# A group's values made behind the step's scores, their split in the same step, and ScalarE with two exponentials first

## The chip, the cores and the metric

The kernel runs on one core of one Trainium2 chip. Its time is the device time in microseconds (us) of the whole launch. The engines are TensorE (PE), VectorE (DVE), ScalarE (ACT), GpSimd (POOL) and SyncE (SP). Each runs its own instructions in order, and they wait for each other only at semaphores.

## What is computed

For 16 batches of 256 tokens with 128 features, a layer norm is followed by causal attention (16 heads of 64) and a small gated feed-forward, and both are added to the input. All is float32.

```python
xn = _layernorm(x, axis=-1)
qkv = jnp.einsum('bse,ehd->bshd', xn, qkv_w) + qkv_b          # q, k, v
logits = jnp.einsum('bqhd,bkhd->bhqk', q, k) / sqrt(64)       # causal mask, softmax
attn = jnp.einsum('bhqk,bkhd->bqhd', probs, v)
att_out = jnp.einsum('bqhd,hde->bqe', attn, out_w) + out_b
r = sigmoid(xr @ W_r.T); k = xk @ W_k.T                       # xr, xk: mixes of xn and the token before
x = x + att_out + r * (relu(k)**2 @ W_v.T)
```

## The kernel before, in words

A batch is worked in four steps (`t` = 0 to 3), and a step handles one group of four heads. The work of a group is spread over four steps, so a step of the program works on several groups at once: it makes the scores of its own group `s`, turns (transposes) the probabilities of group `s-1`, makes the values (probabilities by v) of group `s-2`, and adds the output product of group `s-3`. The middle 14 batches are a loop over `turn`; the last step of the last batch is written out in `drain`.

Each engine has a `step_work` that lists its part of a step by hand, and that order is all the scheduling there is. Waits are counts on semaphores (`exp_done`, `turned`, `pv_done`, `attnT_split`, and so on).

- PE in a step: scores of two pairs of heads (L492) into the four banks `ps_head0` to `ps_head3`; side work 0 and 1 (L424, projections into the banks `ps_side0` and `ps_side1`); the output product (`out_work`, L424 into `ps_out`); side work 2; the turning of four heads (L506) into the same `ps_head` banks; side work 3; and the values (`pv_work`, L547) into `ps_attn`.
- Side work follows the table `JOBS`: step 0 has qk, qk, v, v; step 1 qk, qk, qk and the feed-forward's mix; step 2 qk, v, v and the turning of the next batch's xn (`xT`); step 3 qk, qk and the feed-forward's value product. Jobs 0 and 2 use `ps_side0`, 1 and 3 use `ps_side1`, and each waits until the one before it in its bank was read (mostly by ACT: L640 for qk, L646 for v).
- DVE in a step: masks the four heads and takes their maxima (`top_head`, L741, with `neg_top`), splits the attention result (`split_attn`, L770: `attnT_lo`), inverts sums (L751), normalises heads 0 and 2 (L758), and copies the turned heads 0, 2 and 3 from the banks (`copy_head`, L767). In step 3 it begins with `split_x` (L819), which waits for ACT's `xnT_hi`.
- ACT in a step: `attn_hi` (L680, `ps_attn` to `attnT_hi`), then the exponentials (L664, two instructions a head) and the reads of side work by turns, the copy of head 1 (L674) among them.
- POOL normalises heads 1 and 3 and does small parts; SP issues the transfers.

Scores can start only when the four copies of turned heads of the step before are made, since they write the same banks. Turning needs the maxima of the step's own scores to be taken.

Of the kernel before, what the change touches and what calls it, by code (L numbers as in the profile page):

```python
# [128 lines left out]
def build(nc, x, xT, qkv_w, qkv_b, out_w, out_b, w_r, w_k, w_v, mu_r, mu_k, outT):  # L129
    with ExitStack() as ctx:  # L130
# [61 lines left out]
        ps_attn = bank("ps_attn")  # L192
        ps_out = bank("ps_out")
        ps_side = [bank("ps_side0"), bank("ps_side1")]
# [217 lines left out]
        def _(pe):  # L412
# [149 lines left out]
            def step_work(s):  # L562
                if s.batch():
                    for j in range(PAIRS_PER):
                        score_pair(s, j)
                side_work(s, 0)
                side_work(s, 1)
                out_work(s)
                v_bias_work(s, 0)
                side_work(s, 2)  # L570
                v_bias_work(s, 1)
                for k in range(GROUP):
                    turn_head(s, k)
                side_work(s, 3)
                if s.number() == -2:
                    products_of_zeros(WARM_UP[1])
                pv_work(s)

            def drain(s, s1, s2, s3):

# [36 lines left out]
        @block.scalar  # L617
        def _(act):
            act.dma_start(bias[:], qkv_b).then_inc(bias_in, 16)
            act.dma_start(mu[:, 0:1], mu_r).then_inc(mu_in, 16)  # L620
            act.dma_start(mu[:, 1:2], mu_k).then_inc(mu_in, 16)
            act.dma_start(bo[:], out_b).then_inc(bo_in, 16)

            def upper_weights(c):
                heads = CHUNKS[c]
                act.wait_ge(qkv_w_in[c], 16)
                for n, w in enumerate((wq, wk, wv)):
                    act.copy(w[0][:, heads, :], wqkv[:, heads, n * D:(n + 1) * D]).then_inc(hi_ready[c], 1)

            def side_work(s, i):  # L630
                if not s.has_job(i):
                    return
                kind, *what = JOBS[s.t][i]
                out = ps_side[i % 2]
                if kind != "mix_v" and not (kind == "v" and s.number() == 0):
                    wait(act, side_done[kind], s.job(i))
                if kind == "qk":
                    p = what[0]
                    for n, cols in enumerate((slice(0, TOKENS), slice(TOKENS, 2 * TOKENS))):
                        last = act.activation(qk[:, p, cols], out[:, cols], ACT.Identity, bias=bias[:, n, p:p + 1])  # L640
                    last.then_inc(qk_ready, 1)
                elif kind == "v" and s.number() != 0:
                    half, b = what[0] // QB, what[0] % QB

                    wait(act, pv_done, s.count(STEPS, 2 * (half + 1) - STEPS))
                    act.copy(v[:, b, half * V_COLS:(half + 1) * V_COLS], out[:]).then_inc(v_ready, 1)  # L646
                elif kind == "xT":
                    if not s.first_input():
                        wait(act, mix_done, s.count(1, 1))
                        wait(act, xnT_split, s.count(1, 1))  # L650
                        act.copy(xnT[:, 1:], out[:, 0:TOKENS]).then_inc(xnT_done, 1)
                    act.copy(xnT_hi[:], out[:, 0:TOKENS]).then_inc(xnT_hi_done, 1)
                elif kind == "mix_rk":
                    wait(act, gated_done, s.count(1, 0))
                    act.activation(r_tanh[:], out[:, 0:TOKENS], ACT.Tanh, scale=0.5)
                    act.activation(k_relu[:], out[:, TOKENS:2 * TOKENS],
                                   ACT.Relu).then_inc(relu_done, 1)

            def exp_head(s, k):
                if s.batch():  # L660
                    wait(act, masked_done, s.heads(k))
                    wait(act, turned, s.back(2).heads(k))
                    for b, cols in enumerate(BLOCK_COLS):
                        last = act.activation(probs[:, s.t % 2, k, cols], scores[:, k, cols], ACT.Exp,  # L664
                                              bias=neg_top[:, k, b:b + 1], scale=-1.0,
                                              accum_out=total[:, k, b:b + 1])
                    last.then_inc(exp_done, 1)

            def copy_head(s, k):
                u = s.back(1)  # L670
                if u.batch():
                    wait(act, turned, u.heads(k))
                    wait(act, pv_done, u.back(2).groups())
                    act.copy(probsT[:, u.t % 2, k, :], ps_head[k][:, 0:CAUSAL]).then_inc(probsT_act, 1)  # L674

            def attn_hi(s):
                u = s.back(3)
                if u.batch():
                    wait(act, pv_done, u.groups())
                    act.copy(attnT_hi[:, u.slot(), :], ps_attn[:]).then_inc(attnT_hi_done, 1)  # L680

            def step_work(s):
                attn_hi(s)
                exp_head(s, 0)
                if s.number() == -1:
                    act.wait_ge(bias_in, 16)
                side_work(s, 0)
                if s.number() == 0:

                    side_work(s, 1)  # L690
                    exp_head(s, 1)
                else:
                    exp_head(s, 1)
                    side_work(s, 1)
                exp_head(s, 2)
                side_work(s, 2)
                copy_head(s, 1)
                exp_head(s, 3)
                side_work(s, 3)
                if s.number() in (START, -2):  # L700
                    upper_weights(0 if s.number() == START else 1)

            def drain(s, s1, s2, s3):
                u, u1, u2 = s.back(2), s.back(1), s
                attn_hi(s)
                exp_head(s, 0)
                exp_head(s, 1)
                exp_head(s, 2)
                copy_head(s, 1)
                exp_head(s, 3)  # L710
                act.wait_ge(pv_done, u.groups())
                act.copy(attnT_hi[:, u.slot(), :], ps_side[1][:]).then_inc(attnT_hi_done, 1)
                attn_hi(s2)
                for k in (1, 3):
                    act.wait_ge(turned, u2.heads(k))
                    act.wait_ge(pv_done, u.groups())
                    act.copy(probsT[:, u2.t % 2, k, :], ps_head[k][:, 0:CAUSAL]).then_inc(probsT_act, 1)
                for j in range(PAIRS_PER):
                    cols = slice(j * TOKENS, (j + 1) * TOKENS)
                    act.wait_ge(pv_done, u1.groups() + j + 1)  # L720
                    act.copy(attnT_hi[:, u2.slot(), cols], last_attn[j][:, 0:TOKENS]).then_inc(attnT_hi_done, 1)

            run(act, step_work, drain)

        @block.vector
        def _(dve):
# [43 lines left out]
                dve.tensor_tensor(attnT_lo[:, u.slot(), cols], out, attnT_hi[:, u.slot(), cols].bitcast(F32),  # L770
                                  ALU.subtract).then_inc(attnT_split, 1)

            def split_attn(s, out=ps_attn[:]):
                u = s.back(3)
                if u.batch():
                    wait(dve, attnT_hi_done, u.groups())
                    attn_lo(u, out, slice(0, PAIRS_PER * TOKENS))
# [64 lines left out]
            def step_work(s):  # L842
# [2 lines left out]
                top_head(s, 0)  # L845
                invert_head(u, 3)
                top_head(s, 1)
                split_attn(s)
                top_head(s, 2)
                top_head(s, 3)  # L850
                mix_work(s)
                invert_head(s, 0)
                norm_head(s, 0)
# [22 lines left out]
            def drain(s, s1, s2, s3):  # L876
                u, u1, u2 = s.back(2), s.back(1), s
                invert_head(u1, 3)
                for k in range(GROUP):
                    top_head(s, k)  # L880
                split_attn(s)
                invert_head(s, 0)
                invert_head(s, 1)
                copy_head(s, 0)
                copy_head(s, 2)
                copy_head(s, 3)
                invert_head(s, 2)
                invert_head(s, 3)
                norm_head(s, 0)
                norm_head(s, 2)  # L890
                split_attn(s1, ps_side[1][:])
                copy_head(s1, 0)
                copy_head(s1, 2)
                split_attn(s2)
                late_work(s)
                for j in range(PAIRS_PER):
                    dve.wait_ge(attnT_hi_done, u1.groups() + j + 1)
                    attn_lo(u2, last_attn[j][:, 0:TOKENS], slice(j * TOKENS, (j + 1) * TOKENS))
                mix_work(s1)
                late_work(s3)  # L900
# [26 lines left out]
```

## Time and profile before

| what | value |
|---|---|
| median of 3 runs | 506.26 us (506.24 to 506.29) |
| profiled execution | 506.1 us |
| its span, first to last instruction | 504.3 us |
| mean granted TensorE clock | 1.000 |
| busy: PE, DVE, ACT, POOL | 99%, 86%, 86%, 45% |

The span is what the profile shows; the time of the execution has 1.8 us around it. A busy share is the union of an engine's instructions over the span. PE's end times are modelled, so its start times say more than its busy share; PEld is its loading of weights, which overlaps the products. The chain that ended last is followed back from the last instruction through whatever each step waited for.

### The profile page before, as it was taken

Reading aid. Unit: us, or ns where it says so; the run is one execution under the profiler, and the core shown is the slowest. Engines: PE = TensorE matmul, PEld = TensorE weight load, DVE = VectorE, ACT = ScalarE, POOL = GpSimd, SP = SyncE. Lnnn points to the kernel's source line nnn. Section 1 sums busy time; section 2 is a strip of 40 time slices with the busy share of each in tenths; the row PEclk is TensorE's granted clock in tenths of the full one; section 3 lists DMA queues with packets and bytes.
Section 4 is the critical chain, followed back from the end, with each engine's and each line's share of the span. In section 5 each row is a group of like instructions: output and inputs, shape, how many; then the busy total and the mean of one; then the engine's idle time right before and its main releaser. Section 6 shows DMA issues by size and latency. Waiting matters only on the chain.

```text
span 504.3 us, 16411 instructions
## 1 busy us (share of the span) xinstructions
PE 498.5 (99%) x4377; PEld 429.4 (85%) x4377; DVE 433.0 (86%) x2266; ACT 432.2 (86%) x1542; POOL 227.5 (45%) x420
## 2 busy tenths in 40 slices
PE   8999999999999999999999999999999999999997
PEld 7878888888888888888888888888888888888886
DVE  5998898898888888898888988988888988988876
ACT  5898898898898988988988988988989889889884
POOL 5774435354453444425444353544524444254441
DMA  6000000101001010010100001010010100100000
GB/s 213 14 2 2 23 10 0 31 0 31 0 0 31 0 31 0 0 31 0 31 0 21 10 0 31 0 31 0 0 31 0 31 0 0 31 0 21 3 22 12
DMA packets 11599, 8.78 MB, mean 17 GB/s; under 512 B 1472, under 2 KB 11072, under 8 KB 11584
## 3 DMA queue, kind: packets, MB, share of 16 engines
q1 hardware_dynamic: 11008, 8.59, 5.6%
q8 instruction: 7, 0.11, 0.1%
q10 hardware_dynamic: 576, 0.01, 0.1%
q14 instruction: 8, 0.07, 0.0%
HBM read 6.50 MB, written 2.10 MB: 17 GB/s over the span
## 4 chain that ended last, share of the span: by engine, by line
PE 96%; DVE 2%; issue 1%; ACT 1%; DMA 0%; POOL 0%; DVEq 0%; ACTq 0%; POOLq 0%
PE ps_side L424 32%; PE ps_head L492 19%; PE ps_attn L547 18%; PE ps_head L506 17%; PE ps_out L424 9%; PE ps_side L441 1%; DMA x_in<-x 0%; PE ps_side L547 0%; ACT qk L640 0%; DVE scores L741 0%; DVE probsT L767 0%; DVE xn L827 0%; DVE probs L758 0%; PE ps_out L537 0%; ACT probs L664 0%
## 5 line engine op out<-in xcount | busy, mean ns | idle before, releaser
L664 ACT ACTIVATE probs<-scores,neg_top 128x128 f32<-128x128 f32 (+1 forms) x512 | 229.5, 453 | 60.5 <-DVE neg_top L741 60.5
L352 POOL TENSOR_TENSOR probs<-probs,inv_total 128x128 f32<-128x128 f32 (+1 forms) x256 | 124.3, 506 | 232.0 <-DVE inv_total L751 232.0
L741 DVE CUSTOM_DVE_ANT_0 scores<-ps_head,mask 128x128 f32<-128x128 f32 (+1 forms) x512 | 156.9, 353 | 33.0 <-issue 32.9
L640 ACT ACTIVATE qk<-ps_side,bias 128x256 f32<-128x256 f32 x256 | 104.6, 460 | 0.7 <-PE ps_side L424 0.7
L767 DVE COPY probsT<-ps_head 128x384 f32<-128x384 f32 x191 | 97.0, 547 | 7.4 <-PE ps_head L506 4.0
L492 PE MATMUL ps_head<-qk 64*128 64x256 f32 (+1 forms) x1024 | 101.1, 337 | 0.6 <-ACT probsT L674 0.3
L664 ACT ACTIVATION_READ_ACCUMULATOR probs<-scores,neg_top 128x1 f32 x512 | 100.0, 195 | 0.0
L492 PEld LDWEIGHTS ps_head<-qk 64*128 64x128 f32 x1024 | 83.3, 187 | 17.6 <-issue 10.8
L547 PE MATMUL ps_attn<-probsT,v 128*64 128x256 f32 x992 | 94.3, 332 | 0.1
L506 PE MATMUL ps_head<-ident,probs 128*128 128x128 f32 x768 | 94.3, 273 | 0.0
L506 PEld LDWEIGHTS ps_head<-ident,probs 128*128 128x128 f32 x768 | 86.6, 141 | 4.5 <-issue 0.2
L547 PEld LDWEIGHTS ps_attn<-probsT,v 128*64 128x64 f32 x992 | 61.4, 136 | 30.9 <-DVE probsT L767 5.7
L758 DVE TENSOR_SCALAR probs<-probs,inv_total 128x128 f32<-128x128 f32 (+1 forms) x256 | 77.0, 343 | 2.9
L424 PE MATMUL ps_side<-xnT_hi,wq_hi 128*128 128x256 f32 x128 | 42.6, 333 | 0.6 <-ACT qk L640 0.5
L741 DVE DVE_READ_ACCUMULATOR2_ANT neg_top<- 128x1 f32 x512 | 42.6, 83 | 0.0
L770 DVE TENSOR_TENSOR attnT_lo<-ps_attn,attnT_hi 128x512 fp32r<-128x512 f32 x62 | 42.5, 686 | 0.0
L751 DVE RECIPROCAL inv_total<-total 128x2 f32<-128x2 f32 x256 | 40.0, 156 | 0.2 <-ACT probs L664 0.2
L680 ACT CAST attnT_hi<-ps_attn 128x512 fp32r<-128x512 f32 x62 | 36.9, 595 | 1.3 <-PE ps_attn L547 1.1
L424 PE MATMUL ps_out<-attnT_hi,wo_hi 128*128 128x256 f32 x128 | 37.9, 296 | 0.0
L424 PE MATMUL ps_side<-xnT_lo,wk_hi 128*128 128x256 f32 x128 | 36.0, 281 | 0.0
L424 PE MATMUL ps_side<-xnT_lo,wq_hi 128*128 128x256 f32 x128 | 36.0, 281 | 0.0
L424 PE MATMUL ps_out<-attnT_hi,wo_lo 128*128 128x256 f32 x128 | 36.0, 281 | 0.0
(115 smaller groups left out, 861.1 us busy)
## 6 DMA issues: line engine op xcount, KB each, us to landing
x_in<-x SPq DMA_DIRECT2D x16, 128.0 KB, 2.1
x_res<-xT SPq DMA_DIRECT2D x16, 128.0 KB, 2.2
outT<-y SPq DMA_DIRECT2D x16, 128.0 KB, 1.8
wqkv<-qkv_w SPq DMA_DIRECT2D x4, 384.0 KB, 6.0
wo<-out_w SPq DMA_DIRECT2D x1, 512.0 KB, 8.6
mix_wr<-w_r SPq DMA_DIRECT2D x1, 64.0 KB, 7.0
mix_wk<-w_k SPq DMA_DIRECT2D x1, 64.0 KB, 6.4
mix_wv<-w_v SPq DMA_DIRECT2D x1, 64.0 KB, 6.1
```

The costliest lines, as they stand in the source:

```text
L352: last = pool.tensor_tensor(block_probs, block_probs, inv_total[:, k, b:b + 1].to_broadcast([P, width]), ALU.mult)
L424: mm = pe.matmul(out, weights[a], acts[b], start=first and n == 0, stop=last and n == len(parts) - 1)
L492: mm = pe.matmul(ps_head[2 * j + n][:, cols], qk[at, pair, b * P:(b + 1) * P], qk[at, pair, TOKENS:TOKENS + (b + 1) * P], start=True, stop ...
L506: mm = pe.transpose(ps_head[k][:, cols], probs[:, u.t % 2, k, cols], ident[:])
L547: mm = pe.matmul(out[at, queries], v[:, b, h * D:(h + 1) * D], probsT[:, u.t % 2, 2 * j + n, cols], start=(b == 0), stop=(b == QB - 1))
L640: last = act.activation(qk[:, p, cols], out[:, cols], ACT.Identity, bias=bias[:, n, p:p + 1])
L664: last = act.activation(probs[:, s.t % 2, k, cols], scores[:, k, cols], ACT.Exp, bias=neg_top[:, k, b:b + 1], scale=-1.0, accum_out=total[ ...
L741: last = dve.tensor_tensor_reduce(scores[:, k, cols], ps_head[k][:, cols], mask[:, cols], -D ** -0.5, HIGHEST, ALU.add, ALU.min, neg_top[: ...
L751: dve.reciprocal(inv_total[:, k, :], total[:, k, :]).then_inc(inv_done, 1)
L758: last = dve.tensor_scalar(block_probs, block_probs, inv_total[:, k, b:b + 1], None, ALU.mult)
L767: dve.tensor_copy(probsT[:, u.t % 2, k, :], ps_head[k][:, 0:CAUSAL]).then_inc(probsT_dve, 1)
L770: dve.tensor_tensor(attnT_lo[:, u.slot(), cols], out, attnT_hi[:, u.slot(), cols].bitcast(F32), ALU.subtract).then_inc(attnT_split, 1)
```

## The change

On PE, `pv_work` moves from the end of a step to the place behind the scores. On ACT, `attn_hi` handles the group whose values were made in this same step, and stands behind the exponentials of heads 0 and 1; side work 0 comes behind it, then the exponential of head 2, then side work 1. On DVE, `split_attn` handles the same group and stands behind all four maxima. The drain is adapted.

```diff
@@ PE @@
                 if s.batch():
                     for j in range(PAIRS_PER):
                         score_pair(s, j)
+                pv_work(s)
                 side_work(s, 0)
                 side_work(s, 1)
                 out_work(s)
...
                 side_work(s, 3)
                 if s.number() == -2:
                     products_of_zeros(WARM_UP[1])
-                pv_work(s)
@@ ACT @@
-            def attn_hi(s):
-                u = s.back(3)
+            def attn_hi(u):
...
             def step_work(s):
-                attn_hi(s)
                 exp_head(s, 0)
                 if s.number() == -1:
                     act.wait_ge(bias_in, 16)
-                side_work(s, 0)
                 if s.number() == 0:
 
+                    side_work(s, 0)
                     side_work(s, 1)
                     exp_head(s, 1)
+                    exp_head(s, 2)
                 else:
                     exp_head(s, 1)
+                    attn_hi(s.back(2))
+                    side_work(s, 0)
+                    exp_head(s, 2)
                     side_work(s, 1)
-                exp_head(s, 2)
                 side_work(s, 2)
                 copy_head(s, 1)
                 exp_head(s, 3)
@@ DVE @@
-            def split_attn(s, out=ps_attn[:]):
-                u = s.back(3)
+            def split_attn(u, out=ps_attn[:]):
...
                 top_head(s, 1)
-                split_attn(s)
                 top_head(s, 2)
                 top_head(s, 3)
+                split_attn(s.back(2))
                 mix_work(s)
```

How it stands in the program is shown for two engines, with the waits that an instruction carries in brackets. First PE in the loop, from the end of step 0 to the scores of step 1 (L424 are side products, L547 values, L492 scores). Before:

```order
L424 MATMUL ps_side<-wv_hi,xnT_hi 128x512 [waits xnT_split,qk_ready]
L424 MATMUL ps_side<-wv_lo,xnT_hi 128x512
L424 MATMUL ps_side<-wv_hi,xnT_lo 128x512
L547 MATMUL ps_attn<-probsT,v 64x256 [waits v_ready,attnT_split,probsT_act,probsT_dve]
L547 MATMUL ps_attn<-probsT,v 64x256
L547 MATMUL ps_attn<-probsT,v 64x128 x2
L547 MATMUL ps_attn<-probsT,v 64x256 x2
L547 MATMUL ps_attn<-probsT,v 64x128 x2
L265 REGISTER_ALU [waits qk_ready]
L492 MATMUL ps_head<-qk 128x256 [waits probsT_act,probsT_dve]
```

After, from the first scores of pair 1 in step 0 to the first side product:

```order
L492 MATMUL ps_head<-qk 128x256 [waits probsT_dve]
L492 MATMUL ps_head<-qk 128x256
L492 MATMUL ps_head<-qk 128x128 x2
L265 REGISTER_ALU [waits v_ready,probsT_act,probsT_dve]
L547 MATMUL ps_attn<-probsT,v 64x256 [waits attnT_split]
L547 MATMUL ps_attn<-probsT,v 64x256
L547 MATMUL ps_attn<-probsT,v 64x128 x2
L547 MATMUL ps_attn<-probsT,v 64x256 x2
L547 MATMUL ps_attn<-probsT,v 64x128 x2
L265 REGISTER_ALU [waits gated_done]
L424 MATMUL ps_side<-xnT_hi,wq_hi 128x256 [waits xnT_split]
```

The values left the place ahead of the scores, and stand between the scores and the first side product of the same step. The wait for the copies (`probsT_act`, `probsT_dve`) came with them.

Then ACT in the loop, from the start of step 1 to its second exponential and conversion (L680 and L679 are `attn_hi`, L664 an exponential, L640 the reading of qk). Before:

```order
L680 CAST attnT_hi<-ps_attn 128x512 [waits pv_done]
L265 REGISTER_ALU
L265 REGISTER_ALU [waits masked_done]
L664 ACTIVATE probs,total<-scores,neg_top 128x128 [waits turned]
L664 ACTIVATE probs,total<-scores,neg_top 128x256
L265 REGISTER_ALU
L640 ACTIVATE qk<-ps_side,bias 128x256 [waits side_qk_done]
L640 ACTIVATE qk<-ps_side,bias 128x256
L265 REGISTER_ALU
L664 ACTIVATE probs,total<-scores,neg_top 128x128 [waits turned,masked_done]
L664 ACTIVATE probs,total<-scores,neg_top 128x256
```

After:

```order
L664 ACTIVATE probs,total<-scores,neg_top 128x128 [waits turned]
L664 ACTIVATE probs,total<-scores,neg_top 128x256
L265 REGISTER_ALU
L664 ACTIVATE probs,total<-scores,neg_top 128x128 [waits turned,masked_done]
L664 ACTIVATE probs,total<-scores,neg_top 128x256
L679 CAST attnT_hi<-ps_attn 128x512 [waits pv_done]
L265 REGISTER_ALU
L640 ACTIVATE qk<-ps_side,bias 128x256 [waits side_qk_done]
L640 ACTIVATE qk<-ps_side,bias 128x256
L265 REGISTER_ALU
```

`attn_hi` went from ahead of the first exponential to behind the second, and the first reading of qk from behind the first exponential to behind `attn_hi`.

## Rows read from the trace of the kernel before

**Rows 1.** The page: span, busy time of each engine, and the last chain's shares.
```profile
span 504.3 us, 16411 instructions
...
PE 498.5 (99%) x4377; PEld 429.4 (85%) x4377; DVE 433.0 (86%) x2266; ACT 432.2 (86%) x1542; POOL 227.5 (45%) x420
...
PE 96%; DVE 2%; issue 1%; ACT 1%; DMA 0%; POOL 0%; DVEq 0%; ACTq 0%; POOLq 0%
```

**Rows 2.** The chain that ended last, in time: start us, length us, what.
```profile
244.58 1.51 PE ps_head L492 x16
...
247.70 0.71 PE ps_out L424 x6
...
248.76 1.31 PE ps_head L506 x12
250.07 1.45 PE ps_attn L547 x16
251.53 1.51 PE ps_head L492 x16
...
254.65 0.88 PE ps_out L424 x6
...
275.18 0.85 PE ps_head L492 x7
```

**Rows 3.** Waits: engine and line waited for, us in total, times, longest us.
```profile
ACT probs L664 <- DVE neg_top L741: 60.5, 64, 1.2
...
PEld ps_out L424 <- DVE attnT_lo L770: 2.7, 16, 0.2
```

**Rows 4.** PE, instructions in time, step 3 and the scores of step 0: start, length in us.
```profile
244.51 1.58 PE L492 MATMUL ps_head<-qk 64*128 64x256 f32 x16
...
248.24 0.28 PE L424 MATMUL ps_side<-k_act_hi,mix_w_hi 128*128 128x256 f32 x1
...
248.60 1.47 PE L506 MATMUL ps_head<-ident,probs 128*128 128x128 f32 x12
250.00 1.52 PE L547 MATMUL ps_attn<-probsT,v 128*64 128x256 f32 x16
251.46 1.58 PE L492 MATMUL ps_head<-qk 64*128 64x256 f32 x16
```

**Rows 5.** ACT, instructions in time, steps 3 and 0; brackets: idle before, releaser.
```profile
244.76 0.60 ACT L680 CAST attnT_hi<-ps_attn 128x512 fp32r<-128x512 f32 x1
246.16 0.40 ACT L664 ACTIVATE probs<-scores,neg_top 128x128 f32<-128x128 f32 x1 [0.80 <-DVE neg_top L741]
...
247.06 0.82 ACT L640 ACTIVATE qk<-ps_side,bias 128x256 f32<-128x256 f32 x2
247.77 0.39 ACT L664 ACTIVATE probs<-scores,neg_top 128x128 f32<-128x128 f32 x1
...
250.25 0.46 ACT L674 COPY probsT<-ps_head 128x384 f32<-128x384 f32 x1
...
253.35 0.40 ACT L664 ACTIVATE probs<-scores,neg_top 128x128 f32<-128x128 f32 x1 [1.20 <-DVE neg_top L741]
```

**Rows 6.** DVE, instructions in time, end of step 2 to the next step 2.
```profile
241.97 1.68 DVE L767 COPY probsT<-ps_head 128x384 f32<-128x384 f32 x3 [0.22 <-PE ps_head L506]
...
244.91 0.43 DVE L819 TENSOR_TENSOR xnT_lo<-xnT,xnT_hi 128x256 fp32r<-128x256 f32 x1 [0.35 <-ACT xnT_hi L652]
245.49 0.29 DVE L741 CUSTOM_DVE_ANT_0 scores<-ps_head,mask 128x128 f32<-128x128 f32 x1 [0.16 <-issue]
...
246.69 0.08 DVE L741 DVE_READ_ACCUMULATOR2_ANT neg_top<- 128x1 f32 x1
...
252.56 0.06 DVE L739 MEMSET clear<- 128x1 f32 x1 [0.90 <-PE ps_head L492]
...
260.59 0.29 DVE L741 CUSTOM_DVE_ANT_0 scores<-ps_head,mask 128x128 f32<-128x128 f32 x1 [0.71 <-issue]
...
268.60 0.28 DVE L741 CUSTOM_DVE_ANT_0 scores<-ps_head,mask 128x128 f32<-128x128 f32 x1 [1.20 <-issue]
```

More of the change, by code:

```diff
@@ L704, in drain @@
                 u, u1, u2 = s.back(2), s.back(1), s
-                attn_hi(s)
                 exp_head(s, 0)
@@ L712, in drain @@
                 act.copy(attnT_hi[:, u.slot(), :], ps_side[1][:]).then_inc(attnT_hi_done, 1)
-                attn_hi(s2)
+                attn_hi(u1)
                 for k in (1, 3):
@@ L880, in drain @@
                     top_head(s, k)
-                split_attn(s)
                 invert_head(s, 0)
@@ L890, in drain @@
                 norm_head(s, 2)
-                split_attn(s1, ps_side[1][:])
+                split_attn(u, ps_side[1][:])
                 copy_head(s1, 0)
                 copy_head(s1, 2)
-                split_attn(s2)
+                split_attn(u1)
                 late_work(s)
```

## The prediction

> **What bounds the kernel now.** Read the page first [rows 1]. TensorE (PE) is busy 99% of a span of 504.3 us, and 96% of the chain that ended last is PE. VectorE (DVE) and ScalarE (ACT) are busy 86% each: not the bound, but with only a seventh of their time free. Then the chain in order of time [rows 2]. From one step's scores to the next its pieces touch end to start with nothing of another engine between them; where three rows stand together the reader can add them up: turning 1.31 us from 248.76, values 1.45 from 250.07, scores 1.51 from 251.53. Scores of step 3 begin at 244.58 and again at 275.18, so a batch of four steps takes 30.6 us. One flaw is visible: six output products cost 0.88 in step 0 and 0.71 in the others. The list of waits names it: 2.7 us over 16 times, PE for `attnT_lo` [rows 3]. So whatever PE waits for after the change is added to the time whole, and the most that a perfect order can remove is about 3 us.
>
> The other row there shows the cover: ACT's first exponential of a step waits for DVE's `neg_top`, 60.5 us over 64 times. DVE in its turn stands idle before the first maximum of every step [rows 6]: 0.90 us into step 0 (at 252.56), 0.71 into step 1, 1.20 into step 2, and 0.35 + 0.16 into step 3, on both sides of `split_x`. Both engines finish a step before PE delivers new scores. That slack exists because PE makes the values between the turning and the scores. The change moves exactly that piece.
>
> **The change, part by part.** No instruction is added or removed, no transfer moves, and the queues of SP and POOL are as before. PE has three changes of operand shape a step before (full to values to scores to full) and three after (full to scores to values to full). The rows hold only the old pairs, so the new ones are taken as equal; the bound is in the last paragraph.
>
> (1) *Values behind the scores.* In the middle of a step everything on PE comes 1.45 us later behind the scores than before; from the turning to the next scores there is 1.45 us less. In step 3, which has no side work behind the turning, scores now start where the values did, 250.00, that is 1.40 us behind the start of the turning at 248.60 [rows 4].
>
> (2) *DVE's tail is then late.* After the turning begins, DVE must copy three heads, invert, do the step's late work and normalise head 2 before the next step's maxima. That tail hangs on the turning, while the next scores come 1.45 us earlier behind it. So it is late by 1.45 less its idle time of before [rows 6]. Into step 3: 1.45 - 0.51 = 0.94, with the hand-overs L = 1.05. Into step 0: 1.45 - 0.90 = 0.55. Into steps 1 and 2: 0.74 and 0.25, of which part falls away, as the copies there did not follow the turning at once; I take 0.25 and 0.1 (in step 0 the mixing held them up, which (4) comes to).
>
> (3) *ACT's order.* Before, `attn_hi` (0.60 [rows 5]) ran in ACT's idle time ahead of the first exponential. Now it stands behind two exponentials, then the first side conversion. The first exponential starts 1.65 us behind the scores (244.51 to 246.16); one head takes 0.90 (246.16 to 247.06), a pair of `qk` conversions 0.82 to their end and 0.71 until the next may start [rows 5]. First conversion done: 1.65 + 1.80 + 0.60 + 0.82 = 4.87, plus L. Before it was done at 247.88 - 244.51 = 3.37. Behind it wait the third exponential, the second conversion and the copy of head 1. Who waits for it is PE: side work 2 writes the same bank `ps_side[0]`. PE reaches it at 248.24 - 244.51 + 1.45 = 5.18 [rows 4].
> - Step 3: L = 1.05 gives 5.92, and with 0.08 for the hand-over to PE, an estimate, 6.00. **PE waits 0.82 us.**
> - The copy of head 1, for the next scores: 1.65 + 1.80 + 0.60 + 0.71 + 0.90 + 0.71 + 1.05 = 7.42, copied 0.46 later [rows 5], 7.88. PE arrives at 6.00 + 0.36 + 1.40 = 7.76. **PE waits 0.12, with the hop 0.2.**
> - Step 0: the first exponential starts 253.35 - 251.46 = 1.89 behind the scores there [rows 4, 5]. L = 0.55 less the wait of 0.2 just found, 0.35 to 0.45, say 0.4. Conversion 1.89 + 1.80 + 0.60 + 0.82 + 0.40 + 0.08 = 5.59 against 5.18 to 5.21: **0.38.**
> - Steps 1 and 2: 4.95 plus 0.25 or 0.1 against 5.18: nothing, or 0.05 once.
>
> (4) *The split in the same step.* `attnT_hi` is ready at 1.65 + 1.80 + 0.60 = 4.05. DVE has done two maxima and an inversion 1.20 after 0.98 (245.49 to 246.69 [rows 6]), and two more take less than that again, so all four are done at about 3.3. Now it stands some 0.75 us at `attnT_hi_done`, where it did not wait before. Queued behind it are the mixing, the first inversion and normalisation and the copies. Before, DVE was ready for the first copy 0.22 us ahead of the turned head (241.97 [rows 6]). The turning comes 1.45 later and DVE 0.75 later, so 0.9 us of cover are left, and I cost this at nothing in steps 1 to 3. In step 0 the mixing comes on top and the cover is about used up, hence the 0.25 into step 1. Gained is the wait for `attnT_lo` [rows 3]: output products now find a split made one step earlier. **Minus 0.17 a batch** (0.88 - 0.71 [rows 2]).
>
> Sum: 0.82 + 0.20 + 0.38 + 0.05 - 0.17 = 1.28 us a batch. It occurs 15 times (each turn from step 3 to step 0): 19.2 us. The drain adds some 0.5 us, as its scores also meet late copies. The profiled execution took 506.1 us (span 504.3 and 1.8 around it), against a median of 506.26 of three, so the base is the same within 0.2. 506.1 + 19.2 + 0.5 = 525.8; I take **526**. A difference of under 0.2% (1 us) is about what a measurement of this kernel cannot tell from none.
>
> *Bounds.* Below: no hand-overs, L of only 0.75 in step 3 because the wait of 0.35 for `xnT_hi` may shrink, the 1.65 in step 0 too, and the copy just in time: (4.87 + 0.75 - 5.18) + (4.87 + 0.35 - 5.18) - 0.17 = 0.31 a batch, 5 us in all, 511. Above: 0.15 us of further delay in each of DVE to ACT and PE to DVE: 1.12 + 0.3 + 0.6 + 0.2 - 0.17 = 2.05 a batch, 31 us, 537. I stand between them, nearer to the upper rows, as each term comes from the very stretch.
>
> **A rule against it.** The rows show PE back to back [rows 2], though the weight loads are busy only 85% [rows 1], 75 us less than the span. The Trainium skill, page "Perfetto Trace Analysis", section "Identifying the Most-Contended Engine", says that matmul busy time is a bad measure for TensorE and that the weight loads' share is one to judge headroom by. By it the new waits would fall into those 75 us, and the time would stay at 506. This trace shows no single gap in the chain that could take up a wait, and program order lets no idle time of the loads be saved up for another place. That result is the second rival.
>
> **The rivals.**
> - *All four steps wait* (chance 0.06). If DVE's 0.75 us at `attnT_hi_done` comes through in steps 1 and 2 as well, each step loses about 0.8: 4 x 0.8 x 15 = 48, 554 us. For it: DVE is 86% busy. Against: by (4) the turning arrives later than DVE is free.
> - *No change* (0.06). PE stays the only bound: L would have to be under 0.3 in step 3 (4.87 + 0.3 = 5.17 against 5.18), that is DVE's tail 0.65 us shorter than its rows. 505.5 to 507.
> - *Faster* (0.05). The same, and the 2.7 us at the output products are gone: 503.4. It decides at L = 0.3 as well. For it: the wait is real. Against: the tail's rows.
> - *Slower by little* (0.11): only the lower bound or less, 0.15 to 0.5 us a batch, 508 to 514.
> - The forecast, 514 to 538: 0.72, its own range 516 to 535.
>
> To leave out no more than 2 in 10 the range goes from 508 to 538. Faster 0.05, same 0.06, slower 0.89.
>
> **What the profile of the changed kernel would show.** A batch of about 31.9 us, where it was 30.6. PE waits for ACT `qk` (L640) of near 0.8 in step 3 and 0.4 in step 0, 15 times each, and for ACT `probsT` of 0.2. No wait of PE for `attnT_lo`. DVE waits of 0.75 for `attnT_hi`, once a step. DVE's maxima in step 3 starting near 2.0 us behind the scores instead of 0.98, in steps 1 and 2 near 1.1 to 1.3. ACT's wait for `neg_top` stays near 1 us a step, as ACT loses `attn_hi` from that place. I am wrong if steps 1 and 2 wait too, if the conversions come before PE, or if shape changes cost more in the new order (0.1 us a step would be 6 us).

## The result, and the profile after

The changed kernel takes 518.14 us (median of 4 executions, 517.91 to 519.72) against 506.25: ratio 1.0242, 95% interval 1.0222 to 1.0263. Forecast were 526, with a range of 508 to 538. Of a loss forecast at 19.7 us, 11.9 came.

The page of the changed kernel, answering to [rows 1]:

```profile
span 516.4 us, 16383 instructions
...
PE 506.3 (98%) x4377; PEld 433.9 (84%) x4377; DVE 435.3 (84%) x2266; ACT 431.9 (84%) x1542; POOL 226.8 (44%) x420
...
PE 90%; ACT 4%; issue 3%; DVE 2%; POOL 0%; DVEq 0%; ACTq 0%; POOLq 0%
```

The busy shares hardly fell, 99% to 98%, although the span grew by 12.1 us: a matmul that stands behind a wait is drawn long (0.39 us instead of 0.28 at 256.17 below), so the busy share hides it: the same 4377 products count 7.8 us more. The share of PE in the chain shows it better, 90% instead of 96%.

The chain in order of time, from the scores of step 3 to those of the next step 3, answering to [rows 2]; start us, length us, what:

```profile
250.70 1.51 PE ps_head L492 x16
...
255.66 0.47 ACT qk L640
...
256.17 0.62 PE ps_side L424 x3
256.79 1.31 PE ps_head L506 x12
...
258.13 1.68 PE ps_head L492 x16
...
262.88 0.71 PE ps_out L424 x6
263.59 0.86 PE ps_side L424 x3
...
281.98 1.51 PE ps_head L492 x16
```

A batch is 281.98 - 250.70 = 31.28 us, where it was 30.60. The reader can find the difference piece by piece. In step 3 there are pieces of ACT `qk` and "issue" ahead of side work 2. The output products of step 3 are not in the chain, since the end of that stretch no longer hangs on them. The scores of step 0 take 1.68, with 0.03 ahead, instead of 1.51. The output products of step 0 take 0.71 instead of 0.88, and side work 2 behind them 0.86 instead of 0.70. Steps 1 and 2 are as long as before (8.02 and 7.50 us from scores to scores, the same as before to 0.01).

The list of waits, answering to [rows 3]:

```profile
ACT probs L664 <- DVE neg_top L741: 71.9, 64, 1.9
DVE attnT_lo L770 <- ACT attnT_hi L679: 41.0, 61, 0.7
...
PEld ps_side L424 <- ACT qk L640: 7.9, 17, 1.4
...
PEld ps_head L492 <- ACT probsT L674: 3.6, 14, 0.3
```

New are PE for ACT's `qk` (17 times, 2 of them also before) and for ACT's `probsT` (14 times), once in a batch for each, and DVE for ACT's `attnT_hi`, 0.67 us in every step. In the loop the `qk` row holds step 3 alone. The wait of step 0 is too short for the list, and is read from the rows: ACT's conversion there ends at 262.60 + 0.83 = 263.43, and side work 2 starts 0.05 behind it, 0.17 instead of 0.12 behind the last output product.

```profile
262.60 0.83 ACT L640 ACTIVATE qk<-ps_side,bias 128x256 f32<-128x256 f32 x2
```

```profile
263.48 0.50 PE L424 MATMUL ps_side<-wv_hi,xnT_hi 128*128 128x512 f32 x1
```

The row for `attnT_lo` is gone. But it was not the flaw in step 0 that the prediction took it for. In the kernel before, those 2.7 us lie in step 2, on the weight load alone:

```profile
239.94 0.19 PEld L424 LDWEIGHTS ps_out<-attnT_hi,wo_hi 128*128 128x128 f32 x1 [0.17 <-DVE attnT_lo L770]
```

The output products of step 2 take 0.71 us, so that wait cost nothing. The 0.88 of step 0 comes from a shorter wait for the same tile that the list does not hold: the split ends at 254.48 (253.80 + 0.68), and the first output product starts at 254.54, 0.17 behind the product ahead of it. Experiment 7 tells the two apart.

PE, ACT and DVE in the same stretch, in order of time, answering to [rows 4], [rows 5] and [rows 6]. First PE, step 3 and the scores of step 0:

```profile
249.01 1.47 PE L506 MATMUL ps_head<-ident,probs 128*128 128x128 f32 x12
...
250.63 1.58 PE L492 MATMUL ps_head<-qk 64*128 64x256 f32 x16
...
255.70 0.28 PE L424 MATMUL ps_out<-attnT_hi,wo_lo 128*128 128x256 f32 x1
256.17 0.39 PE L424 MATMUL ps_side<-k_act_hi,mix_w_hi 128*128 128x256 f32 x1 [0.19 <-ACT qk L640]
256.39 0.28 PE L424 MATMUL ps_side<-k_act_lo,mix_w_hi 128*128 128x256 f32 x1
...
256.63 1.47 PE L506 MATMUL ps_head<-ident,probs 128*128 128x128 f32 x12
258.13 1.68 PE L492 MATMUL ps_head<-qk 64*128 64x256 f32 x16
```

ACT:

```profile
253.05 0.40 ACT L664 ACTIVATE probs<-scores,neg_top 128x128 f32<-128x128 f32 x1 [1.30 <-DVE neg_top L741]
...
254.82 0.56 ACT L679 CAST attnT_hi<-ps_attn 128x512 fp32r<-128x512 f32 x1
255.29 0.83 ACT L640 ACTIVATE qk<-ps_side,bias 128x256 f32<-128x256 f32 x2
...
257.60 0.47 ACT L674 COPY probsT<-ps_head 128x384 f32<-128x384 f32 x1
...
260.36 0.40 ACT L664 ACTIVATE probs<-scores,neg_top 128x128 f32<-128x128 f32 x1 [1.40 <-DVE neg_top L741]
```

DVE, from the copies of step 2 on:

```profile
249.53 1.68 DVE L767 COPY probsT<-ps_head 128x384 f32<-128x384 f32 x3 [0.89 <-PE ps_head L506]
...
251.58 0.54 DVE L758 TENSOR_SCALAR probs<-probs,inv_total 128x128 f32<-128x128 f32 x2
252.03 0.42 DVE L818 TENSOR_TENSOR xnT_lo<-xnT,xnT_hi 128x256 fp32r<-128x256 f32 x1
252.38 0.28 DVE L741 CUSTOM_DVE_ANT_0 scores<-ps_head,mask 128x128 f32<-128x128 f32 x1
...
255.42 0.69 DVE L770 TENSOR_TENSOR attnT_lo<-ps_attn,attnT_hi 128x512 fp32r<-128x512 f32 x1 [0.64 <-ACT attnT_hi L679]
...
257.16 1.68 DVE L767 COPY probsT<-ps_head 128x384 f32<-128x384 f32 x3 [0.32 <-PE ps_head L506]
```

One hand-over after the other can be followed here. The turning of step 2 starts at 249.01. DVE's copies start at 249.53, its last normalisation at 251.58, `split_x` at 252.03 and the first maximum at 252.38, which is 1.75 us behind the scores of 250.63, where it was 0.98. ACT's first exponential follows at 253.05, `attn_hi` at 254.82, the first conversion at 255.29; it ends at 256.12. PE, which issued its last output product at 255.70, starts side work 2 at 256.17, 0.05 us behind that end.

### The profile page after: what moved, and what is told of

Read it like the earlier page. It is cut to its first block, busy times and chain, and to the rows that moved or that the text cites. A ratio compares the mean times of both kernels' runs of the same rounds, so it can differ in the third digit from the quotient of the medians.

```text
span 516.4 us, 16383 instructions
## 1 busy us (share of the span) xinstructions
PE 506.3 (98%) x4377; PEld 433.9 (84%) x4377; DVE 435.3 (84%) x2266; ACT 431.9 (84%) x1542; POOL 226.8 (44%) x420
## 4 chain that ended last, share of the span: by engine, by line
PE 90%; ACT 4%; issue 3%; DVE 2%; POOL 0%; DVEq 0%; ACTq 0%; POOLq 0%
PE ps_side L424 32%; PE ps_head L492 18%; PE ps_attn L547 16%; PE ps_head L506 15%; PE ps_out L424 7%; ACT qk L640 2%; ACT probs L664 2%; PE ps_attn L415 1%; PE ps_side L441 1%; DVE probs L758 1%; DVE probsT L767 1%; DVE scores L741 0%; ACT attnT_hi L679 0%; PE ps_out L537 0%; PE ps_side L547 0%
## 5 line engine op out<-in xcount | busy, mean ns | idle before, releaser
L664 ACT ACTIVATE probs<-scores,neg_top 128x128 f32<-128x128 f32 (+1 forms) x512 | 228.6, 451 | 71.9 <-DVE neg_top L741 71.9
L741 DVE CUSTOM_DVE_ANT_0 scores<-ps_head,mask 128x128 f32<-128x128 f32 (+1 forms) x512 | 152.6, 351 | 0.2 <-issue 0.2
L767 DVE COPY probsT<-ps_head 128x384 f32<-128x384 f32 x191 | 98.8, 551 | 25.8 <-PE ps_head L506 20.8
L640 ACT ACTIVATE qk<-ps_side,bias 128x256 f32<-128x256 f32 x256 | 103.9, 466 | 0.7 <-PE ps_side L424 0.7
L492 PE MATMUL ps_head<-qk 64*128 64x256 f32 (+1 forms) x1024 | 103.0, 340 | 0.8 <-ACT qk L640 0.3
L492 PEld LDWEIGHTS ps_head<-qk 64*128 64x128 f32 x1024 | 84.9, 186 | 21.4 <-DVE probsT L767 5.1
L664 ACT ACTIVATION_READ_ACCUMULATOR probs<-scores,neg_top 128x1 f32 x512 | 99.1, 194 | 0.0
L547 PE MATMUL ps_attn<-probsT,v 128*64 128x256 f32 x992 | 94.3, 332 | 0.1
L547 PEld LDWEIGHTS ps_attn<-probsT,v 128*64 128x64 f32 x992 | 61.4, 136 | 25.5 <-DVE probsT L767 0.3
L424 PE MATMUL ps_side<-xnT_hi,wq_hi 128*128 128x256 f32 x128 | 42.7, 334 | 1.3 <-ACT qk L640 1.3
L741 DVE DVE_READ_ACCUMULATOR2_ANT neg_top<- 128x1 f32 x512 | 41.5, 81 | 0.0
L424 PE MATMUL ps_out<-attnT_hi,wo_hi 128*128 128x256 f32 x128 | 36.3, 284 | 0.0
L424 PE MATMUL ps_out<-attnT_lo,wo_hi 128*128 128x256 f32 x128 | 36.1, 282 | 0.0
L424 PE MATMUL ps_side<-xnT_lo,wk_hi 128*128 128x256 f32 x128 | 36.0, 281 | 0.0
L424 PE MATMUL ps_side<-xnT_lo,wq_hi 128*128 128x256 f32 x128 | 36.0, 281 | 0.0
L424 PE MATMUL ps_out<-attnT_hi,wo_lo 128*128 128x256 f32 x128 | 36.0, 281 | 0.0
```

Of the source, the lines that this page charges most:

```text
L424: mm = pe.matmul(out, weights[a], acts[b], start=first and n == 0, stop=last and n == len(parts) - 1)
L492: mm = pe.matmul(ps_head[2 * j + n][:, cols], qk[at, pair, b * P:(b + 1) * P], qk[at, pair, TOKENS:TOKENS + (b + 1) * P], start=True, stop ...
L547: mm = pe.matmul(out[at, queries], v[:, b, h * D:(h + 1) * D], probsT[:, u.t % 2, 2 * j + n, cols], start=(b == 0), stop=(b == QB - 1))
L741: last = dve.tensor_tensor_reduce(scores[:, k, cols], ps_head[k][:, cols], mask[:, cols], -D ** -0.5, HIGHEST, ALU.add, ALU.min, neg_top[: ...
L767: dve.tensor_copy(probsT[:, u.t % 2, k, :], ps_head[k][:, 0:CAUSAL]).then_inc(probsT_dve, 1)
```

## The experiments

Theory A is the chain of hand-overs: DVE's tail behind the turning is late in step 3, so ACT's exponentials are, so the bank of side work 2 and the copy of head 1 are, and PE waits for them. Theory B is that only ACT's order counts (`attn_hi` ahead of the conversion). Theory C is that the new neighbours on PE cost the time.

**1. Splitting xnT behind the first maxima** (DVE, acts in step 3 only).

```diff
             def step_work(s):
                 u = s.back(1)
-                split_x(s)
                 top_head(s, 0)
+                split_x(s)
                 invert_head(u, 3)
```

> The changed kernel with one edit: in step 3 VectorE takes the maxima of head 0 first and splits xnT behind them. Theory A (hand-over chain: VectorE's tail after the turning makes the first exponential of step 3 late, so ScalarE frees the bank of side work 2 late, and TensorE waits there): the first exponential of step 3 comes 0.35 us earlier, the wait of TensorE in step 3 falls from 0.46 to about 0.1, the batch from 31.28 to 30.93 us, the time from 518.1 to about 513. Theory B (only ScalarE's order counts, attn_hi ahead of the first qk conversion): no change, 518. Theory C (the new neighbours on TensorE cost the time): no change, 518.

Measured: 516.25 us (514.78 to 516.56), ratio to the kernel before 1.0186 (1.0169 to 1.0203). Three of the four executions had a mean granted clock of 0.997, which costs about 1.5 us (last section); the one at 1.000 took 514.78, 3.3 less than the changed kernel's 518.1, which is 15 x 0.22. The profiled execution shows the end of step 3 in its chain:

```profile
255.53 0.71 PE ps_out L424 x6
256.24 0.59 PE ps_side L424 x3
...
258.17 1.68 PE ps_head L492 x16
```

The first exponential came 0.33 us earlier behind the scores (2.09 instead of 2.42), as A has it, but PE won only 0.22: the batch took 31.06. ACT's rows show where the rest went:

```profile
252.97 0.40 ACT L664 ACTIVATE probs<-scores,neg_top 128x128 f32<-128x128 f32 x1 [0.96 <-DVE neg_top L741]
...
253.95 0.41 ACT L664 ACTIVATE probs<-scores,neg_top 128x128 f32<-128x128 f32 x1
...
255.31 0.84 ACT L640 ACTIVATE qk<-ps_side,bias 128x256 f32<-128x256 f32 x2
```

The exponential of head 1 starts 0.98 behind that of head 0, where it was 0.89. The split now stands between the two maxima on DVE, and the maximum of head 1 is read only at 253.83, 0.12 ahead of that exponential. So the conversion ends 5.27 us behind the scores (256.15 - 250.88) instead of 5.49, which is 0.22 earlier, and PE follows it 0.05 later as before. What is left at side work 2 is a wait of 0.12 (its start is 0.24 behind the last output product, not 0.12) and 0.10 for the restart (last section). Theories B and C had no change here, and there is one. Only the size was less than A's.

**2. `attn_hi` behind the first conversion** (ACT).

```diff
+                    side_work(s, 0)
                     attn_hi(s.back(2))
-                    side_work(s, 0)
                     exp_head(s, 2)
```

> The changed kernel with one edit: on ScalarE attn_hi comes behind the first side conversion instead of ahead of it. Theory B: the bank is free 0.47 us earlier, the waits of TensorE for qk in steps 3 and 0 vanish (0.46 and 0.16 a batch), 518 goes to about 509. Theory A: the conversion is earlier, but VectorE's split is 0.7 us later, which is more than the cover of 0.3 us that it has ahead of the copies in step 3; copies and maxima get later, so the waits come back in other places: 518 to 528, not faster. Theory C: 518.

Measured: 532.52 us, ratio 1.0516 (1.0499 to 1.0534), worse than either theory's number. Waits of this version:

```profile
DVE attnT_lo L770 <- ACT attnT_hi L679: 88.3, 61, 1.9
...
PEld ps_head L492 <- DVE probsT L767: 17.5, 42, 0.9
...
PEld ps_head L492 <- ACT probsT L674: 8.9, 14, 0.7
```

The wait of PE for `qk` in the loop is gone, as B said. But DVE now stands 88.3 us at `attnT_hi` instead of 41.0, and PE waits at the scores for the copies of both engines, in all four steps. So B is out: `attn_hi` early in ACT's order hurts the conversion, and late it hurts the split. A had the direction, and 4.5 us too little.

**3. Turning ahead of side work 2 in step 3** (PE).

```diff
-                side_work(s, 2)
+                if s.t != 3:
+                    side_work(s, 2)
                 v_bias_work(s, 1)
                 for k in range(GROUP):
                     turn_head(s, k)
+                if s.t == 3:
+                    side_work(s, 2)
                 side_work(s, 3)
```

> The changed kernel with one edit: in step 3 TensorE turns the four heads first and makes side work 2 (the feed-forward's value product) behind them. Theory A: the wait for qk in step 3 goes (0.46), but the scores of step 0 then come when ScalarE's copy of head 1 is not made, since that copy is as late as everything on ScalarE in step 3: the wait for probsT grows from 0.17 to about 0.5. Little gain, 514 to 518. Theory B: the wait goes and nothing takes its place, 511. Theory C: 518.

Measured: 514.21 us, ratio 1.0156 (1.0139 to 1.0173), at the lower edge of A (B had 511, C 518). The wait for `qk` is gone from the loop, and step 3 is as long as before the edit (7.51 us, by PE's starts): the next wait in line took all of it.

```profile
PEld ps_head L492 <- ACT probsT L677: 10.3, 14, 1.3
```

That row was 3.6 us in the changed kernel. The 0.25 us a batch that were won lie in step 0: its first exponential no longer starts late (1.90 us behind the scores, was 2.23).

**4. One more copy in front of `attn_hi`** (ACT; a dose of the suspected cost).

```diff
                     wait(act, pv_done, u.groups())
+                    if u.number() is None or u.number() < BATCHES * STEPS - 3:
+                        wait(act, spare_done, u.count(STEPS, u.t))
+                        act.copy(spare[:], ps_attn[:]).then_inc(spare_done, 1)
                     act.copy(attnT_hi[:, u.slot(), :], ps_attn[:]).then_inc(attnT_hi_done, 1)
```

> The changed kernel with one more copy of the same size (128x512 of ps_attn to a spare tile) on ScalarE directly ahead of each attn_hi, about 0.47 us a step. Theory A: the waits for qk grow by about the copy in steps 3 and 0 and appear in steps 1 and 2, VectorE's split is 0.47 later too: 1.2 to 2.2 us a batch more, 536 to 552. Theory B: the same in steps 3 and 0 only or a little less, 532 to 540. Theory C: ScalarE has the time to spare, 518 to 520.

Measured: 543.83 us, ratio 1.0746 (1.0729 to 1.0764), inside A's range (B had 532 to 540, C 518 to 520).

```profile
DVE attnT_lo L775 <- ACT attnT_hi L684: 70.2, 61, 1.2
...
PEld ps_side L426 <- ACT qk L642: 32.2, 60, 1.4
```

All four steps wait now, 60 times instead of 17 (a batch is 32.97 us, 0.47 to 0.49 more in steps 0, 1 and 3 and 0.24 in step 2, by PE's starts). The copy takes 0.47 to 0.48 from its start to the next one's. So in steps 0 and 3 ACT's time passes on one for one, and steps 1 and 2 had 0.0 and 0.25 us of room before it. ACT had nothing to spare, which is against C.

**5. Edits 1 and 3 together.**

> The changed kernel with both single edits that helped: in step 3 VectorE splits xnT behind the maxima of head 0, and TensorE turns the heads ahead of side work 2. Theory A (one hand-over chain, so the edits help each other): with the first exponential of step 3 0.35 us earlier, the copy of head 1 is 0.35 earlier too, and the wait for it at the scores of step 0 that was left in the version with the turning first (0.4 a batch over the kernel before) falls to 0.1 or 0.15: 508 to 510. If the edits only added up (0.22 and 0.27 us a batch of 0.67), 0.18 would be left, 509 to 511; if the second had taken all that the first can give, 514.

Measured: 510.75 us, ratio 1.0088 (1.0073 to 1.0104). The batch took 30.78 by PE's starts, 0.18 over before: 0.50 won, where the single edits had won 0.22 and 0.25. That is about their sum, not the more that A hoped for. The first exponential of step 0 was on time already with edit 3 alone, so edit 1 could win nothing there a second time. What is left, 0.32 us against the kernel of experiment 7, is all in step 3.

**6. Also the copy of head 1 ahead of the second conversion in step 3** (ACT).

```diff
                     exp_head(s, 2)
+                    if s.t == 3:
+                        copy_head(s, 1)
                     side_work(s, 1)
                 side_work(s, 2)
-                copy_head(s, 1)
+                if s.t != 3:
+                    copy_head(s, 1)
```

> The version with both edits (510.75), and in step 3 ScalarE copies head 1 ahead of the second qk conversion instead of behind it. Theory A: what is left of the loss sits in one place, the scores of step 0 waiting for ScalarE's copy of head 1 (0.34 us a batch in step 3); the copy is then 0.7 us earlier, the conversion that it passes is wanted only by the second pair of scores, 0.75 us later. The wait goes and the batch is that of TensorE's own work, 30.45 us as in the version of before with the early split: 504 to 506.5. If something else holds step 3 (VectorE's copies, its maxima), no more than a third of the 0.34 comes back: 509 to 511.

Measured: 506.02 us (11 executions, 505.77 to 507.78), ratio 1.0002 (0.9993 to 1.0011). The chain of step 3:

```profile
246.76 1.51 PE ps_head L492 x16
...
252.05 1.31 PE ps_head L506 x12
253.36 0.35 PE ps_side L424 x3
253.72 1.51 PE ps_head L492 x16
```

Nothing but PE is left in it: 253.72 - 246.76 = 6.96 us for the step, and 30.47 for the batch, with the values behind the scores. That excludes C: three changes of operand shape a step in the new order cost what they did in the old one (30.46 in experiment 7, which has the old one). The Trainium skill, page "TensorEngine Tiling (Array Packing)", section "Key Properties", says that a change of tiling mode drains the engine. The trace agrees, if an operand shape is taken for such a mode: behind a change of shape the first two products start 0.23 us apart and the next 0.12 (252.96, 253.19 and 253.31 in the kernel before), and it is the same 0.23 behind the values in the changed kernel (261.19 and 261.42).

The loop is then as good as that of experiment 7, but the time is 1.6 us longer. That part lies outside the loop, and this edit does not touch it.

**7. The kernel before, with the split earlier in step 0** (DVE).

```diff
                 invert_head(u, 3)
+                if s.t == 0:
+                    split_attn(s)
                 top_head(s, 1)
-                split_attn(s)
+                if s.t != 0:
+                    split_attn(s)
```

> The kernel before (values at the end of the step) with one edit: in step 0 VectorE splits the attention result behind the maxima of head 0 and the inversion instead of behind those of head 1, so 0.56 us earlier. That is the only place where the output products waited for the split (0.88 us instead of 0.71, 15 times). If that wait is all that the change could win, this wins it without moving anything on TensorE: 506.3 - 15 x 0.17 = 503.7. If the maxima of head 1, 0.6 us later, make ScalarE late in step 0, 505 to 507.

Measured: 504.38 us (5 executions, 504.12 to 504.46), ratio 0.9961 (0.9948 to 0.9975): faster than both kernels. The scores of step 3, the output products of step 0, and the next scores of step 3:

```profile
243.69 1.51 PE ps_head L492 x16
...
253.75 0.72 PE ps_out L424 x6
...
274.15 0.85 PE ps_head L492 x8
```

The batch is 30.46, and the output products of step 0 take 0.72 us instead of 0.88: PE no longer waits in them. The row in the list of waits is as it was, which shows that it never stood for this loss:

```profile
PEld ps_out L424 <- DVE attnT_lo L770: 2.7, 16, 0.2
```

All that the change could win in the loop is won by moving one instruction of DVE.

**8 and 9. Each part of the change alone.** What is left out of each is the other part of the change, and nothing of the computation. PE's part (`pv_work` moved, ACT and DVE as before), and ACT's and DVE's part (orders as in the change, but for the group before; values at the end).

> One part of the change alone: the values stand behind the scores on TensorE, ScalarE and VectorE keep the order of before (attn_hi of the group before at the start of the step, the split behind two maxima). The values then wait in each step for the split of the same step (scores 0.98 + 1.2 + 0.6 = 2.8 us behind the start of the scores, against 1.5), about 1.3 us a step and more where it feeds back: theory A 570 to 630. If the place of the values alone were the cost that was measured (12 us), 518.

> The other part alone: values at the end of the step, ScalarE with two exponentials first and attn_hi of the group before behind them, the split behind four maxima. The output products then wait for the split (ready at about 4.7 us behind the scores, wanted at 3.1): 1.6 us a step, 560 to 610. If ScalarE's order alone were the cost that was measured, 518.

Measured, one execution each: 658.61 and 626.88 us. The largest wait of PE in each:

```profile
PE ps_attn L547 <- DVE attnT_lo L770: 103.8, 60, 2.3
```

```profile
PEld ps_out L424 <- DVE attnT_lo L772: 114.9, 60, 2.0
```

Neither part stands by itself; the change is one for three engines. Both cost more than the estimate (630 and 610 were its upper ends). The mean granted clock was 0.971 and 0.989 as well, so part of that time is no wait of the program, and the sizes are rough.

## Why the prediction was right, and where not

*PE is the bound, every new wait counts whole.* Right. The waits in the chain make up the difference of the batch: 0.45 + 0.20 + 0.16 - 0.17 = 0.64 of 0.68 us. The weight loads were busy 85% before and 84% after, and the waits did not fall into the 75 us that this leaves free: the time is 518, not 506. The Trainium skill, page "Perfetto Trace Analysis", section "Identifying the Most-Contended Engine", would have TensorE's headroom judged by that share, beside the share of the peak rate (MFU). Taken as room for waits it did not hold here, where the order of the products is fixed.

*Where the waits come.* Right: step 3 at side work 2, the scores behind it, step 0 at side work 2, nothing in steps 1 and 2, DVE 0.67 us at `attnT_hi` (0.75 forecast). The gain of 0.17 came too, in step 0 as said, though the row of the list that was read as its source, 2.7 us for `attnT_lo`, is another wait that cost PE nothing.

*The terms.* One by one, forecast and measured: side work 2 in step 3 0.82 and 0.45; the scores of step 0 0.20 and 0.20; side work 2 in step 0 0.38 and 0.16; the gain -0.17 and -0.17; the batch 1.28 and 0.68. **The step that was mis-sized is (2), the lateness L**, with a smaller part from (3):
- L was put at 1.05. It is 1.75 - 0.98 = 0.77. Of the error of 0.28, 0.11 were added for hand-overs, which the idle times already held. The other 0.17 are overlaps. The tail was computed as lengths as drawn with idle time between them, but the next instruction of a queue starts ahead of the drawn end. In the kernel before, the last normalisation starts at 244.01, is drawn to 244.55, and 0.35 of idle time follow; `split_x` at 244.91 is drawn to 245.34, and 0.16 follow. In the changed kernel the same three starts, 251.58, 252.03 and 252.38, are 0.45 and 0.35 apart, with no idle time, and not 0.54 and 0.43. So 0.09 + 0.08 = 0.17 more than the idle time could be made up.

```profile
244.01 0.54 DVE L758 TENSOR_SCALAR probs<-probs,inv_total 128x128 f32<-128x128 f32 x2
```

- The 0.35 in front of `split_x`, a wait for ACT's `xnT_hi`, were rightly counted as cover: that conversion came earlier too (2.37 us behind the start of the turning, was 3.05). The lower bound put L at 0.75, near the 0.77, but took off the same idle time a second time. That it came close is luck.
- `attn_hi` was entered with its whole length, 0.60. The next instruction starts 0.47 behind it (254.82 to 255.29). In a queue the time from start to start counts, and the length only for the one that waits for the last instruction.
- Step 3: 0.28 + 0.13 and 0.06 of rounding and hand-over make the wait 0.35 instead of 0.82. PE's restart, which the sum left out, adds 0.10: 0.45.
- Step 0: ACT's conversion ends 0.24 earlier than forecast, by the same 0.13 and a lateness of 0.34 (2.23 - 1.89) instead of 0.40, the rest small. PE comes 0.09 later than forecast, as its scores took 1.68. That leaves a wait of 0.05, and with a restart of 0.11 the 0.16 measured.

*Copy of head 1.* The size 0.20 was right, and partly by luck. Of it some 0.1 is the wait for ACT's copy (257.60 + 0.47 = 258.07 against a start at 258.13), and some 0.1 lies between the two pairs of scores, as DVE's copy of head 3 ends at 258.84, 0.71 behind their start: the second pair starts at 258.89, next to no wait, but its first two groups of products are then 0.32 apart, where 0.22 is normal. That copy was not in the sum. Experiment 3 removed this second part (its scores take 1.58), experiment 6 the first too.

*The loop and the rest.* 15 x 0.68 = 10.2 of the 12.1 us. Of the other 1.9, 0.45 lie behind the last scores, where 0.5 had been given. The rest, 1.4, lies in the first two batches, which the prediction had not walked through. By the starts of the scores, 0.29 of it stands ahead of the first scores (9.45 against 9.16), 0.48 in step 1 of the first batch, 0.37 more than the loop loses in its step 3 and 0.26 more in step 0 of the second. Which waits these are was not tried.

*The rivals.* "No change" and "faster" named L as the switch. That a smaller lateness gives less loss is shown by experiment 1. That nothing would be lost at an L under 0.3 was not tried: experiments 3 and 6 took the waits away by the order on PE and ACT. "All four steps wait" needs more ACT time; 0.48 us of it is enough (experiment 4).

## What to carry to other kernels

Where one engine is back to back, its order is also the timetable of the others: a piece of work that is moved takes its cover along. Ask for each engine how much it was idle at the point that now comes earlier, and whether what it waited for there comes earlier too. Add up a queue from start to start, not by drawn lengths, and follow the lateness through the queue to the first instruction that the bound engine waits for. And look first whether the wait to be removed can be removed on the engine that causes it: here one instruction of VectorE in one of four steps gave 1.9 us, and the change on three engines lost 12.

## What the runs showed of the hardware

*A restart of PE costs about 0.1 us beyond the wait.* In the rows of PE above the products of side work 2 start at 256.17 and 256.39, 0.22 apart; where PE has not waited the same two start 0.12 apart. The weight load of a product starts 0.11 ahead of it where PE runs through (248.13 and 248.24 in the kernel before); behind the wait both start at 256.17. So a wait of almost nothing is dear: in the kernel before, the first output product of step 0 could start only 0.05 us late, and the step lost 0.17, all of which experiment 7 won back. At a change of operand shape nothing is added: in experiment 3 the scores behind the turning and side work waited 0.48 for ACT's copy, and still took 1.58 us, as without a wait.

*The granted clock.* Some executions of the changed versions take 1.5 us longer than the others with a mean granted clock of 0.997. In the profile of experiment 6 all of it is in one stretch, with 1.00 ahead of it and behind it (us; busy time of PE, PEld, DVE, ACT, POOL; granted clock, DMA share, GB/s):

```profile
20.00:30.00 10.00, 9.70 (x66) 7.71 (x67) 6.71 (x37) 7.64 (x29) 4.83 (x12) 0.83 0.04 13
```

A mean of 0.83 over 10 us is a third of them at 1.2 GHz in place of 2.4: about 1.7 us of work are lost. PE had more gaps ahead of it than the kernel before has (busy 8.91 of the 10 us from 10 to 20 in experiment 1, which has the same dip, against 9.53). But the changed kernel had 8.84 there and kept 1.00 in its profile, so what decides it is open. The kernel before stayed within 0.42 us in 15 executions.
